# A decoder layer on eight cores: row order of the replicated keys, and the arithmetic and order of the context product

**Trace summary.** How to read it: one execution, slowest core, us unless ns; L and a number is a source line. 1 busy time by engine, 2 the same in 40 slices (tenths; PEclk the granted TensorE clock), 3 DMA queues, 4 the chain that set the end, 5 groups by cost and what they waited for, 6 DMA issues and landing times.

```text
span 264.6 us, 5729 instructions; the slowest of 8 cores (259.1 to 264.6 us)
## 1 busy us (share of the span) xinstructions
PE 237.5 (90%) x2312; PEld 173.4 (66%) x2312; DVE 153.4 (58%) x359; ACT 129.1 (49%) x255; POOL 68.7 (26%) x101
## 2 busy tenths in 40 slices
PE   1589999998889985888969999999999999999995
PEld 1167656467778863655646676666666655999995
DVE  0433238543878256389748877888888014276445
ACT  3022421375895344015644877757666851664230
POOL 6000230035042040003032991002749100019200
PEclk9999999999999999799986999999999999999999
DMA  6899891000000599999947254000033400000001
GB/s 147 216 345 254 223 264 52 1 1 0 2 0 1 105 122 121 123 121 124 128 67 229 83 159 123 2 2 0 6 119 117 126 4 0 0 2 0 2 0 40
DMA packets 18720, 22.71 MB, mean 86 GB/s; under 512 B 2339, under 2 KB 15332, under 8 KB 18694
## 3 DMA queue, kind: packets, MB, share of 16 engines
q1 hardware_dynamic: 18694, 22.35, 39.6%
HBM read 16.24 MB, written 0.26 MB: 62 GB/s over the span
## 4 chain that ended last, share of the span: by engine, by line
PE 74%; DVE 12%; issue 4%; ACT 3%; DMA 3%; POOL 1%; SPq 1%; DVEq 0%; ACTq 0%
PE psum L554 13%; PE psum L749 12%; PE psum L708 9%; PE psum L731 8%; PE psum L667 7%; PE psum L559 7%; PE psum L647 4%; DVE xmax L1109 4%; DMA X<-in_x 3%; PE psum L578 3%; PE psum L637 2%; DVE ks_wq L1070 2%; PE psum L627 1%; ACT PX L918 1%; DVE PA L1023 1%
## 5 line engine op out<-in xcount | busy, mean ns | idle before, releaser
L1109 DVE TENSOR_REDUCE xmax<-psum 128x1 f32<-128x448 f32 (+1 forms) x128 | 68.5, 570 | 22.4 <-PE psum L708 21.6
L918 ACT ACTIVATE PX<-psum 128x1024 f32<-128x1024 f32 (+1 forms) x56 | 53.7, 962 | 25.7 <-PE psum L731 25.1
L1271 POOL TENSOR_TENSOR w3p<-w,w3p 128x512 fp32r<-128x512 f32 (+1 forms) x30 | 31.8, 1096 | 29.6 <-ACT w3p L936 29.2
L749 PE MATMUL psum<-PX,Vc 128*17 128x128 f32 (+1 forms) x896 | 36.7, 281 | 3.1 <-issue 2.1
L667 PE MATMUL psum<-ks_made 128*128 128x512 f32 (+2 forms) x56 | 26.5, 632 | 4.1 <-DMA ks_made<-in_wT_v 3.6
L749 PEld LDWEIGHTS psum<-PX,Vc 128*17 128x17 f32 (+1 forms) x896 | 20.3, 98 | 14.5 <-issue 10.3
L554 PE MATMUL psum<-XT,w3p 128*128 128x256 f32 x192 | 24.2, 283 | 0.3 <-issue 0.3
L554 PEld LDWEIGHTS psum<-XT,w3p 128*128 128x128 f32 x192 | 23.4, 191 | 0.8 <-issue 0.8
L708 PE MATMUL psum<-ks_wq,QS 112*128 112x448 bf16 x64 | 20.8, 355 | 0.1
L708 PE MATMUL psum<-ks_made,QS 112*128 112x448 bf16 x64 | 18.4, 338 | 1.6 <-ACT QS L905 0.8
L559 PE MATMUL psum<-XT,ks_wq 128*128 128x256 f32 x80 | 18.7, 380 | 0.0
(11 more groups left out here) (156 smaller groups left out, 354.1 us busy)
## 6 DMA issues: line engine op xcount, KB each, us to landing
ks_made<-kp SPq DMA_DIRECT2D x14, 200.1 KB, 9.9
ks_wq<-kp SPq DMA_DIRECT2D x14, 200.1 KB, 21.8
ks_wq<-in_L_attn_Wq SPq DMA_DIRECT2D x4, 512.0 KB, 9.9
wo<-in_L_attn_Wo SPq DMA_DIRECT2D x1, 2048.0 KB, 15.5
w<-in_L_ffn_Wg SPq DMA_DIRECT2D x8, 256.0 KB, 2.8
w<-in_L_ffn_Wu SPq DMA_DIRECT2D x8, 256.0 KB, 3.1
w<-in_L_ffn_Wd SPq DMA_DIRECT2D x8, 256.0 KB, 4.1
ctxk<-in_ctx SPq DMA_DIRECT2D x1, 768.0 KB, 10.9
```

The source lines that it names most:

```text
L749: mm = pe.matmul(OBv[32 * h:32 * h + VW, v // (MIX + 1), (g % 2) * P:(g % 2 + 1) * P], Vc[0:kn, v, GH * g + h, :], PX[0:kn, s % XP_RING, k ...
L918: act.activation(PX[0:kn, s % XP_RING, 0:nt, :], psum[0:kn, b:b + nt, :], ACT.Exp, scale=float(XD) ** -0.5).then_inc(done, 1)
L1109: dve.tensor_reduce(xmax[:, ph, h, w, i:i + 1], src[:, 0:MAX_CHUNKS[c][1]], X_AXIS, ALU.max).then_inc(done, 1)
L1271: ins = pool.tensor_tensor(w3p[ex][:, 1, j, f, :], w3[:, ex % W_RAW, j, f, :], w3p[ex][:, 0, j, f, :].bitcast(F32), ALU.subtract)
```

**Old kernel.**

| what | value |
|---|---|
| time, median of 3 runs | 266.37 us |
| the profiled execution, its own time | 266.39 us |
| span of its slowest core (core 4); of the others | 264.6 us; 259.1 to 264.4 us |
| busy: TensorE, VectorE, ScalarE, GpSimd | 237.5, 153.4, 129.1, 68.7 us |
| chain that ended last: TensorE, VectorE, issue, ScalarE, DMA | 74%, 12%, 4%, 3%, 3% |
| VectorE on 128x512 fp32 (line 1023, three of them before 80 us) | 691 ns each |
| GpSimd subtraction of 128x512 fp32 (line 1271) | 1096 ns each |
| VectorE copy of a query part (line 1099), on the chain | 0.30 us |
| TensorE busy from 20 to 60 us | 39.3 of 40 us |
| the 28 replicating DMAs (line 530): issued, and all landed | 85.9 to 110.0 us, before 136.9 us |
| first use of the replicated keys: groups 0 and 2 | 104.2 and 130.1 us |

**Reference program.**

```python
x = x + attn(layernorm(x))
x = x + xattn(layernorm(x), context)
x = x + ffn(layernorm(x))

q = rms_norm(linear(x, q_w, q_b), norm_q_w).reshape(B, L, NH, HD)
k = rms_norm(linear(ctx_txt, k_w, k_b), norm_k_w).reshape(B, -1, NH, HD)
v = linear(ctx_txt, v_w, v_b).reshape(B, -1, NH, HD)
...
out = (attention(q, k_img, v_img) + attention(q, k, v)).reshape(B, L, DIM)
return linear(out, o_w, o_b)
```

**Patch.** Three things. The replicated keys and queries take another order of rows: the seven parts of one dimension stand in adjacent rows, so part `i` is every seventh row from row `i`, where it was a block of 16. The product of the text tiles 2 to 9 (chunks 1 to 4) runs as three fp32r products of a high and a low half, for which ScalarE rounds the weights and each chunk to fp32r, GpSimd subtracts for the low half of the weights and VectorE for that of each chunk. And the order at the start changes: the second tile's product comes before the transposes of x, and the transposes of chunks 1 and 2 come after the first key projection. The new buffers share the space of OT, and so the key kinds are staged in QS.

```diff
@@ -77,6 +77,7 @@
 KW_RING = 3
 CHUNKS = [(0, 2), (2, 4), (4, 6), (6, 8), (8, 10), (10, 11), (11, 13)]
 NCH = len(CHUNKS)
+SPLIT = range(1, 5)
 NORM_BATCHES = [(0, 6), (6, 13)]
 VW = XD + 1
 
@@ -131,7 +132,7 @@
 
 
 
-FRONT = [(("ak", 0), 0), (("ak", 1), 1), (("aq", 0), 1), (("aq", 1), 1), (("ak", 2), 1), (("ak", 3), 2), (("vt", 0), 1), (("vt", 1), 0),
+FRONT = [(("ak", 1), 0), (("aq", 0), 1), (("aq", 1), 1), (("ak", 2), 1), (("ak", 3), 2), (("vt", 0), 1), (("vt", 1), 0),
          (("aq", 2), 1), (("aq", 3), 2), (("aq", 4), 1), (("kind",), 0), (("aq", 5), 1), (("aq", 6), 0), (("aq", 7), 0)]
 
 
@@ -149,13 +150,13 @@
                                          [("ks", 5), ("kt", 6), ("kp", 4)], [("ks", 6), ("kp", 5)],
                                          [("kp", 6), ("krow",)] + [("kd", g) for g in range(NG)])]
 
-    def product(self):
+    def product(self, ahead=True):
 
         t = self.made
         self.made += 1
         j, i = chunk_of(t)
         last = t + 1 == CHUNKS[j][1]
-        return [("kv", t)] + self.squares(t) + ([("ct", j + 2)] if last and j + 2 < NCH else [])
+        return [("kv", t)] + self.squares(t) + ([("ct", j + 2)] if ahead and last and j + 2 < NCH else [])
 
     def squares(self, until):
         out = [("sq", t) for t in range(self.squared, until)]
@@ -173,7 +174,9 @@
 def schedule():
 
     context = Context()
-    ev = [("ln",), ("ct", 0)] + context.product() + [("xt",), ("ct", 1)]
+    two = context.product() + context.product(ahead=False)
+    ev = [("ln",), ("ct", 0)] + [e for e in two if e[0] == "kv"] + [("xs",), ("xt",)] + [e for e in two if e[0] == "sq"]
+    ev += [("ak", 0), ("ct", 1), ("ct", 2)]
     for e, keys in FRONT:
         for _ in range(keys):
             ev += context.product()
@@ -317,7 +320,7 @@
         qraw = sb("qraw", [P, NT, D])
         qres = xn
         qparts = sb("qparts", [P, NT, NH, XROWS], BF16)
-        qpart = qparts[:, :, :, 0:KROWS].rearrange("p u h (i d) -> p u h i d", d=XD)
+        qpart = qparts[:, :, :, 0:KROWS].rearrange("p u h (d i) -> p u h i d", d=XD)
         sumsq_q = sb("sumsq_q", [P, NT])
         q_rstd = sb("q_rstd", [P, NT])
         xmax = sb("xmax", [P, NPH, GH, 2, NCHK - 1])
@@ -350,6 +353,9 @@
             V = sb("V", [P, 3, HKV * HD], stack=sa)
             PA = sb("PA", [P, P_RING, 512], stack=sa)
             PT = sb("PT", [P, 2, 512], stack=sa)
+            with ExitStack() as sk:
+                xkv_hl = sb("xkv_hl", [P, 2, FT, 2 * D], F32R, stack=sk)
+                ctx_hl = sb("ctx_hl", [P, 2, 2, FT, S], F32R, stack=sk)
             OT = sb("OT", [P, HQ, S], stack=sa)
             mask = sb("mask", [P, 3, 4, P], BF16, stack=sa)
             rowmax = sb("rowmax", [P, P_RING, 4], stack=sa)
@@ -358,7 +364,7 @@
             rowinv = sb("rowinv", [P, P_RING, 4], stack=sa)
             norm_k = sb("norm_k", [P, 2, FT], stack=sa)
             ctxk = sb("ctxk", [P, KT_TILES, D], stack=sa)
-            kindf = OT[0:2, :, :].rearrange("p h n -> p (h n)")[:, 0:NKEY]
+            kindf = QS[0:2, :, :, :].rearrange("p g h n -> p (g h n)").bitcast(F32)[:, 0:NKEY]
             kind = qparts[0:2, :, :, :].rearrange("p u h n -> p (u h n)")[:, 0:NKEY]
             sumsq = sb("sumsq", [P, KT_TILES], stack=sa)
             k_rstd = sb("k_rstd", [P, KT_TILES], stack=sa)
@@ -404,6 +410,7 @@
         load_xkv = [sem("load_xkv_txt"), sem("load_xkv_img")]
         load_kvb = [sem("load_kvb_txt"), sem("load_kvb_img")]
         exp_first = sem("exp_first")
+        xkv_hi, xkv_lo, ctx_hi = sem("xkv_hi"), sem("xkv_lo"), sem("ctx_hi")
         ctx_loaded = [sem(f"ctx_loaded{i}") for i in range(4)]
         const_ready = sem("const_ready")
         sums_cleared = sem("sums_cleared")
@@ -527,7 +534,7 @@
                     g = arg[0]
                     half, r = divmod(g, 2)
                     for i, (pk, _) in enumerate(PARTS):
-                        sp.dma_start(KS[half][XD * i:XD * (i + 1), r, :, :], kp[64 * r:64 * r + 64, pk, half, :]).then_inc(ks_loaded[g], 16)
+                        sp.dma_start(KS[half][i:KROWS:NPART, r, :, :], kp[64 * r:64 * r + 64, pk, half, :]).then_inc(ks_loaded[g], 16)
                 elif kind_ == "wrd":
                     sp.dma_start(wr[:, :, :], a["L0_ffn_Wr"].rearrange("(f p) n -> p f n", p=P)).then_inc(load_r, 16)
                     sp.dma_start(tri[:, :, :], a["c_tri"]).then_inc(load_r, 16)
@@ -662,7 +669,11 @@
                     wait_read(pe, "ct", j)
                     for i in {0: (0,), MIX: (1,)}.get(t, ()):
                         pe.wait_ge(load_xkv[i], 32)
-                    for i, r0, r1 in kinds_of(t):
+                    if t == CHUNKS[SPLIT[0]][0]:
+                        pe.wait_ge(xkv_lo, 1)
+                    for f in range(FT if j in SPLIT else 0):
+                        mm = product(dst, lambda p: ctx_hl[:, j % 2, p, f, i0 * P:(i0 + 1) * P], lambda p: xkv_hl[:, p, f, :], f == 0, f == FT - 1)
+                    for i, r0, r1 in kinds_of(t) if j not in SPLIT else ():
                         for f in range(FT):
                             mm = pe.matmul(dst[r0:r1, :], ctxT[:, j % 2, f, i0 * P + r0:i0 * P + r1], xkv_w[i][:, f, :],
                                            start=(f == 0), stop=(f == FT - 1))
@@ -854,7 +865,13 @@
                 elif kind_ == "ct":
                     k0, k1 = chunk_keys(arg[0])
                     wait_full(act, *e)
-                    act.activation(ctxT[:, arg[0] % 2, :, 0:k1 - k0], src_f[:, :, 0:k1 - k0], ACT.Copy).then_inc(done, 1)
+                    if arg[0] in SPLIT:
+                        act.activation(ctx_hl[:, arg[0] % 2, 0, :, :], src_f, ACT.Copy).then_inc(ctx_hi, 1)
+                    else:
+                        act.activation(ctxT[:, arg[0] % 2, :, 0:k1 - k0], src_f[:, :, 0:k1 - k0], ACT.Copy).then_inc(done, 1)
+                elif kind_ == "xs":
+                    act.wait_ge(load_xkv[0], 32)
+                    act.activation(xkv_hl[:, 0, :, :], xkv_w[0], ACT.Copy).then_inc(xkv_hi, 1)
                 elif kind_ == "sq":
                     t = arg[0]
                     kn = key_count(t)
@@ -1035,6 +1052,11 @@
                     src, done = bank[b], bank_free[b]
                     wait_full(dve, "o", t)
                     dve.tensor_tensor(X[:, t, :], X[:, t, :], src[:, 0:D], ALU.add).then_inc(done, 1)
+                elif kind_ == "ct" and arg[0] in SPLIT:
+                    j = arg[0]
+                    dve.wait_ge(ctx_hi, j - SPLIT[0] + 1)
+                    dve.tensor_tensor(ctx_hl[:, j % 2, 1, :, :], src.rearrange("p (f n) -> p f n", f=FT), ctx_hl[:, j % 2, 0, :, :].bitcast(F32),
+                                      ALU.subtract).then_inc(done, 1)
                 elif kind_ == "kv":
                     t = arg[0]
                     wait_full(dve, *e)
@@ -1218,6 +1240,8 @@
             pool.memset(Vc[HALF:P, MIX, :, :], 0.0).then_inc(v_init, 1)
             pool.wait_ge(v_init, 2)
             pool.memset(Vc[0:HALF, MIX + 1, :, :], 0.0).then_inc(v_init, 1)
+            pool.wait_ge(xkv_hi, 1)
+            pool.tensor_tensor(xkv_hl[:, 1, :, :], xkv_w[0], xkv_hl[:, 0, :, :].bitcast(F32), ALU.subtract).then_inc(xkv_lo, 1)
             pool.wait_ge(load_ident, 16)
             pool.wait_ge(load_mask, 16)
             pool.tensor_copy(identb[:, :], ident[:, :])
```

**Predicted.** TensorE was taken to set the pace between 18 and 60 us. The sum was 266.4 - 3.4 (tiles) - 2.8 (start) + 0.5 (subtractions, strided writes) - 0.5 (standstill) = 260.2 us; forecast 260.0 us, range 256.5 to 263.5 us.

**Outcome.** The edit cost 2.7% of the run time.

The changed kernel took 275.44 us (median of 4 runs, 271.10 to 276.24), the kernel before beside it 265.81 us. The ratio is 1.027, with a 95% interval of 1.014 to 1.040: slower, where 260.0 us was forecast.

What follows compares the result with a forecast made beforehand.

Steps and rivals of the forecast that it cites:

- TensorE sets the pace from 18 to 60 us, and what is saved there moves everything behind it: Between 18 and 60 us TensorE is almost never idle, so time saved there was claimed to move all later work.
- An fp32r tile costs 1.3 us in place of 1.72, eight save 3.4 us: Context tiles on TensorE: six fp32r products of 0.22 us replace 1.72 us in fp32, 0.42 us saved per tile.
- The early second tile is free and takes the slow work with it: 2.8 us: At the start, the second tile fills TensorE's layer-norm wait: 1.7 us and 1.8 us of slow work saved, less 0.7 us.
- VectorE has room for four more subtractions: Four subtractions of 0.69 us on VectorE, which has room and a chunk of lead, were counted as 0.3 us cost.
- The strided writes cost 0.2 us on the chain: Writing the query parts in the interleaved order was claimed to add 0.2 us on the chain.
- The key copies get no slower, perhaps much faster, and the first maxima do not wait for them; less of TensorE's standstill behind them is worth 0.5 us: Key copies at 122 GB/s spread over more partitions; less of core 4's standstill of about 2 us may gain 0.5 us.
- The strongest way to a slower kernel, slower copies: Strided rows slow key copies from some 50 to 75 us, giving about 275 us; slower by over 0.5% had chance 0.04.

**Why the prediction was wrong.**

The main cause is the interleaved order of rows. With queries and keys put back to blocks of 16 rows, and the fp32r products and the new start kept, the middle core (the median of the eight cores' spans, 262.2 us before the change) took 260.8 us in place of 268.1 us. It costs in two ways, and each was shown by itself:

- **Strided writes of the queries.** A query part is now written to every seventh bf16 element. VectorE's casts of 128x256 went from 0.29 to 0.68 us, its subtraction into that layout from 0.43 to 1.17 us, and ScalarE's copies from 0.41 to 1.20 and 1.43 us and, for two parts, from 0.63 to 2.25 us. With the queries alone put back (a kernel for timing only, as its scores are other numbers) the middle core went from 268.1 to 263.1 us; with GpSimd held out of the way it was 263.4 to 256.6 us, 6.8 us.
- **GpSimd on top of VectorE.** The interleaved keys are copied faster, in 32 us in place of 50 us, and the load of the experts' weights, which waits for the copies and for an addition on VectorE, is issued at 118.4 us in place of 136.9 us. GpSimd then splits the weights from 134.8 us on, in place of 143.5 us, just while VectorE writes the second query tile's parts. That stretched these instructions to 1.4 to 2.0 us. One added wait that holds GpSimd until they are done took the changed kernel's middle core from 268.1 to 263.4 us. With fast copies the overlap caught all four instructions on every core and TensorE waited over 5 us, but they are not its only way in. With the keys alone put back it still caught the last one to three of the four on all eight cores, with queries and keys in blocks it occurred on one core of eight, and on six when a chunk's transposes were moved besides. The wait for GpSimd was not tried in a kernel with both in blocks.

With both costs removed, queries in blocks and GpSimd held, and the keys still interleaved, the middle core took 256.6 us. That is 5.6 us less than the 262.2 us before the change, so the gains were there, and 11.5 us of cost (268.1 less 256.6) lay on top of them.

Both meet near 140 us: TensorE waits 6.35 us for VectorE and then works at the lower clock (granted 0.50 from 144 to 148 us). The loss can be dated on core 0. The gain of the front, 3.1 us, is lost by 104 us, where the products for the maxima start at 103.9 us, against 104.0 us before. The output copy of the first pair of phases, which ends TensorE's wait at 150.1 us before, does so at 155.2 us: 5.1 us later, and 5.1 us is also the difference of core 0's spans at the end (267.9 less 262.8).

Point by point:

- **TensorE sets the pace from 18 to 60 us, and what is saved there moves everything behind it.** Right: what was saved by 22 us and what the tiles saved behind it added up, and at 63 us the changed kernel was 3.1 us ahead (62.94 against 66.04 us for the same transposes). Forecast were 6.2 us.
- **An fp32r tile costs 1.3 us in place of 1.72, eight save 3.4 us.** Mis-sized: the six matmuls of a tile took 1.38 us, 0.23 us each, but the stretch with the eight tiles went from 26.5 to 24.3 us (22.25 to 48.74 us before, 21.31 to 45.63 us after), so they saved 2.2 us.
- **The early second tile is free and takes the slow work with it: 2.8 us.** Mis-sized: the product behind the second key projection starts at 21.31 us, against 22.25 us before, so it is 0.9 us. Both tiles ran slow, eight matmuls in 6.29 us, or 0.79 us each against 0.43 us later. So the second one ended 1.3 us after x could have been transposed before (15.1 against 13.8 us). Then TensorE waited 0.69 us for the copy of x and 0.44 us for the context.
- **VectorE has room for four more subtractions.** Right: TensorE waited for it once, 0.41 us, as it did before the change.
- **The strided writes cost 0.2 us on the chain.** This is the step that failed. On the chain of the first query tile, from the scaling of the queries to their transposes, 2.65 us became 5.58 us, 2.9 us more, and the second tile cost more still. The 0.2 us rested on no measured strided write. The first cast alone grew by 0.4 us, and the other 2.5 us came from ScalarE's three copies behind it, which both read and write the new layout.
- **The key copies get no slower, perhaps much faster, and the first maxima do not wait for them; less of TensorE's standstill behind them is worth 0.5 us.** The speed was right (200 to 210 GB/s in place of 122), and the standstill did go: in no kernel with interleaved keys did it occur. That nothing else would follow from faster copies was wrong. The question to ask was who starts earlier when they end: GpSimd, beside VectorE.
- **The strongest way to a slower kernel, slower copies,** did not occur: they got faster. The result lies where that sentence put it, at 275 us, for other reasons, which is chance. Its sum was off too: 75 us of copies from 85.9 us on end near 161 us, not 155.

The Trainium skill bears on both costs. On the page "SBUF — State Buffer", under "Door 1: The DMA port swizzle", it says that SBUF is accessed in lines of 16 bytes and that accesses which go to another line each time pay a penalty. The trace agrees that there is a penalty: with 14 bytes from one element to the next, so that seven steps of eight reach another line, the subtraction that writes them takes 2.7 times as long and ScalarE's copy 2.9 to 3.5 times. The same section says that a stride is free up to 8 bf16 elements; the trace does not bear that out, since a stride of 7 cost this much. No run tried another stride. Under "Who interferes with whom" the same page says that VectorE and GpSimd share a pair of ports which one holds for a whole instruction, and that instructions with two SBUF inputs, or casts in a two-port mode, contend, whereas `tensor_reduce` never does. The trace agrees here too: the casts and subtractions took 1.2 to 2.0 us beside GpSimd, while each maximum over 448 columns took 0.62 us as ever.

The slowest core adds to this: the medians of its time are 9.6 us apart (275.44 less 265.81), those of the middle core only 5.9 us. In the profiled execution core 3 took 273.9 us, 6 us more than core 0. The third chunk's load of the context came late there, and TensorE, after that wait, took 3.62 us for a projection of 1.89 us:

```profile
22.07 1.08 PE L664 MATMUL psum<-ident,ctxk 128*128 128x128 f32 x4 [3.57 <-DMA ctxk<-in_ctx]
22.95 3.62 PE L566 MATMUL psum<-XT,ks_made 128*128 128x256 f32 x8
```

The kernel before has this wait as well (3.50 us on core 1 of its profile). That the change makes it more frequent, because it reaches that load earlier, was not shown. With those transposes moved 5 us later, in a kernel with queries and keys in blocks, no core waited in the profile, and the middle core took 261.9 us against 260.8 us; but GpSimd was on top of VectorE on more cores there, so the cost of the wait stays open.

**What to carry to other kernels.**

A new layout for a transfer is also a new layout for every instruction that writes or reads the tile, on every engine: take each of them from the profile and price it with the new stride before counting the transfer's gain. And when a transfer gets faster, follow what it releases. Here the copies freed a queue, weights came early, and GpSimd's work, which was off the path, slid onto the moment when TensorE depends on VectorE. One wait that held it back took the middle core from 268.1 to 263.4 us in the changed kernel, and from 263.1 to 256.6 us in the one whose queries were back in blocks, which computes other scores and shows only the time.

**What the runs showed of the hardware.**

- bf16 elements 14 bytes apart: a VectorE cast of 256 elements per partition rose from 0.29 to 0.68 us, a subtraction that writes them from 0.43 to 1.17 us, one that only reads them from 0.43 to 0.58 us; ScalarE's copy that reads and writes them rose from 0.41 to 1.20 us for the second query tile and to 1.43 us for the first.
- VectorE beside GpSimd's fp32 casts and subtractions: contiguous casts and subtractions went from 0.29 and 0.43 us to 1.24 to 1.44 us each. GpSimd was slowed less: three subtractions went from 3.72 us to 3.9 us, and to 4.2 to 4.4 us where VectorE's writes were strided.
- Copies within SBUF that write 16 adjacent partitions moved 122 GB/s, those that write every seventh partition 200 GB/s or more, both in pieces of the same size. The Trainium skill's page "SBUF — State Buffer", section "Door 1: The DMA port swizzle", says that a DMA's bandwidth depends on how many of the 16 ports its partitions reach; the trace agrees.
- TensorE stood still around the end of the slow key copies on four cores of the kernel before (2.1 us, put down to "issue") and on all eight with both in blocks (0.5 to 3.8 us). It went on 0.4 to 0.9 us after the load that waits for the copies was issued. With interleaved keys no core did, and with keys in blocks and strided queries it was at most 0.3 us. What TensorE lacked was not shown.
